# A two-layer graph network: heads and first nodes taken from destinations on the chip, and normalised features made again in layer 2 instead of stored

**Profile.** The page is one execution under the profiler, slowest core; times in us unless marked ns, Lnnn a source line. Parts: engine busy times, 40 slices in busy tenths (PEclk is TensorE's granted clock), DMA queues, the critical chain, the costliest instruction groups (busy, mean ns, idle before and its releaser), DMA issues.

```text
span 1071.1 us, 24234 instructions
## 1 busy us (share of the span) xinstructions
PE 952.1 (89%) x9842; PEld 633.5 (59%) x9842; DVE 700.8 (65%) x1223; ACT 606.0 (57%) x1361; POOL 383.8 (36%) x214
## 2 busy tenths in 40 slices
PE   3676567559979999999999999999999999999995
PEld 2665556546756676666666765555555555555554
DVE  3668768499978999999999993133333333333333
ACT  2999468078868989899888884122222212221222
POOL 3566306547973675655550180001000000000000
PEclk9989988868989999999999999999999999999998
DMA  9999999316651666655556701157777777777710
GB/s 271 351 405 366 341 331 394 106 35 212 213 177 60 220 220 220 212 166 174 167 173 202 229 2 33 40 198 244 241 241 245 245 245 245 245 245 245 245 35 18
DMA packets 210580, 221.06 MB, mean 206 GB/s; under 512 B 7070, under 2 KB 186578, under 8 KB 210331
## 3 DMA queue, kind: packets, MB, share of 16 engines
q1 hardware_dynamic: 196991, 204.22, 56.6%
q0 software_dynamic: 4944, 10.26, 3.0%
q10 hardware_dynamic: 8524, 4.94, 1.5%
HBM read 140.63 MB, written 75.55 MB: 202 GB/s over the span
## 4 chain that ended last, share of the span: by engine, by line
PE 66%; POOL 6%; DVE 4%; ACT 3%; issue 1%; DMA 1%; POOLq 0%
PE dense_p L1620 43%; PE win_p L1612 10%; POOL ql L1281 4%; PE win_p L1708 4%; PE win_p L1716 2%; PE win_p L1699 2%; DVE st L1451 2%; POOL ql L1286 1%; DVE adj_all L1451 1%; ACT uv L1490 1%; PE lin_p L1675 1%; PE win_p L1684 1%; PE lin_p L1637 1%; ACT adj_all L1576 1%; PE code_p L1600 1%
## 5 line engine op out<-in xcount | busy, mean ns | idle before, releaser
L1576 ACT CAST adj_all<-win_p 128x392 f16<-128x392 f32 x784 | 348.2, 497 | 44.8 <-PE win_p L1612 19.6
L1620 PE MATMUL dense_p<-adj_all,g_all 128*128 128x448 f16 x1372 | 364.6, 353 | 0.2 <-ACT adj_all L1576 0.2
L1612 PEld LDWEIGHTS win_p<-adj_all,st 128*128 128x128 f16 x3136 | 214.3, 101 | 138.5 <-DVE adj_all L1451 25.5
L1620 PE MATMUL dense_p<-adj_all,total 128*128 128x448 f16 x1372 | 275.1, 353 | 0.0
L1612 PE MATMUL win_p<-adj_all,st 128*128 128x98 f16 x3136 | 255.7, 212 | 17.5 <-DVE adj_all L1451 12.2
L1451 DVE TENSOR_TENSOR st<-iota_lo,code 128x2048 f16<-128x2048 f16 x196 | 241.9, 1234 | 9.2 <-PE win_p L1612 5.8
L1620 PEld LDWEIGHTS dense_p<-adj_all,total 128*128 128x128 f16 x1372 | 133.0, 98 | 135.3 <-issue 26.6
L1451 DVE TENSOR_TENSOR adj_all<-iota_mv,code 128x1568 f16<-128x1568 f16 x196 | 192.7, 983 | 0.0
L751 PE MATMUL agg_p<-ahot,arows 128*64 128x64 f32 x3240 | 119.4, 240 | 45.2 <-DVE ahot L478 17.0
L751 PEld LDWEIGHTS agg_p<-ahot,arows 128*64 128x64 f32 x3240 | 114.4, 155 | 51.0 <-issue 50.9
L1278 POOL CAST start_i<-start 112x2 int32<-112x2 f32 x12 | 93.7, 7807 | 74.7 <-PE code_p L1600 74.7
(11 more groups left out here) (214 smaller groups left out, 739.2 us busy)
## 6 DMA issues: line engine op xcount, KB each, us to landing
adj_d<-adj_all SPq DMA_DIRECT2D x12, 5488.0 KB, 18.8
adj_all<-adj_d SPq DMA_DIRECT2D x12, 5488.0 KB, 18.5
arows<-in_edge_attr_dram SPq DMA_DIRECT2D x45, 960.0 KB
arows<-in_edge_attr_dram SPq DMA_DIRECT2D x9, 640.0 KB
ql<-h_d SPq DMA_DIRECT2D x14, 224.0 KB, 3.4
uv<-agg SPq DMA_DIRECT2D x28, 112.0 KB, 2.9
h<-in_x_dram SPq DMA_DIRECT2D x4, 768.0 KB
xt<-in_x_dram SPq DMA_DIRECT2D x13, 224.0 KB, 2.8
```

The source lines that it names most:

```text
L1576: nc.scalar.copy(adj[:, b % 2, :, j * GN + k * WN:j * GN + (k + 1) * WN], win_p[:, n % 4, 0:WP * MV].rearrange("p (h d) -> p h d", d=WN)). ...
L1612: ins = nc.tensor.matmul(win_p[:, n % 4, 0:WP * MV] .rearrange("p (h c t) -> p h c t", c=WP, t=PN)[:, :, c, :], st[:, i % 2, k // UW, pair ...
L1620: ins = nc.tensor.matmul(dense_p[:, half, 0:BN], g[:, c, s, :], adj[:, half, c, :], start=(c == 0 and s == 0), stop=(c == HI - 1 and s == 1))
```

**Timings so far.**

| | us |
|---|---|
| three runs | 1064.67, 1071.71, 1074.57 |
| median | 1071.71 |
| the profiled execution | 1072.96 |
| its span, first to last instruction | 1071.1 |
| TensorE busy | 952.1 (89%) |
| VectorE busy | 700.8 (65%) |
| ScalarE busy | 606.0 (57%) |
| GpSimd busy | 383.8 (36%) |
| mean granted clock of TensorE | 0.961 of full |

**Task.**

```python
h = relu(layernorm(x))
deg = segment_sum(ones, dst); dis = rsqrt(max(deg, 1)); norm = dis[src] * dis[dst]
g = relu(segment_sum((h @ W1)[src] * norm, dst) + b1)      # layer 1
g = relu(segment_sum((g @ W2)[src] * norm, dst) + b2)      # layer 2
x = x + (h + g) * 0.5
h = relu(layernorm(x))
agg = segment_sum(edge_attr, dst)                          # 206250 x 64
z = leaky_relu(concat(h, agg, u) @ w1 + c1); z = leaky_relu(z @ w2 + c2)
out = x + z @ w3 + c3
```

**Change tried.**

**Heads.** A head is now every 160th destination within `adst`: 8 in each of 162 rows, so 1296. VectorE copies them out of `adst` (81x16), fills those ahead of the first edge with a large number, and multiplies them by the identity, spread over 81 columns each (`spread`, 81x1296). A matmul of ones with `spread` puts all 1296 into each partition, now into the PSUM of `tp` and `rank_p`, after ScalarE has taken `relT` out of `tp`. ScalarE copies the three parts to `heads_b`. The load `heads_i` and both VectorE copies go. The row fetches use row numbers times 160, less an offset, with a table one element wide.

**First nodes.** `base_i` is made from `base_q` by two small transposes and six small ScalarE copies, and is laid out four to a unit. The two loads go. VectorE reads the three values of a unit with one call instead of three.

**Counts.** ScalarE's activation gives counts in edges at once, so VectorE's last step of them is a plain addition.

**Normalised features.** `h_d` goes: its four stores, its 14 loads (`load_h`) and SP's waits for them. Instead `rstd` and `shift` are transposed (98x128), stored in 49 KB, and loaded behind the weights as `rs_g`; a transpose and one VectorE product by 0.5 give `rs_half`. GpSimd's `add_half` makes h/2 from `xt`: four products and additions of 112x128 with factors by partition, a maximum with 0 of 112x512, then the addition as before.

The diff, cut to its core:

```diff
+BW = 4
...
-SR = 150
-NSR = E // SR
+SR = 160
+RA = AE // SR
+RT = 2 * RA
+NSR = RT * AH
+SKIP = -(-OVER // SR)
+LEAD = SKIP * SR - OVER
...
-        h_d = scratch("h_d", (NP, F), F32)
+        rs_d = scratch("rs_d", (2 * NP,), F32)
...
-            heads_i = sb("heads_i", [1, NSR], I32, pre)
-            heads = sb("heads", [1, NSR], F32, pre)
+            heads = sb("heads", [AH, RT], F32, pre)
+            spread = sb("spread", [AH, RT, AH], F32, pre)
...
+            rs = sb("rs", [P, 2, HI], F32, ph)
+            rstd, shift = rs[:, 0, :], rs[:, 1, :]
+            rsT = sb("rsT", [2 * HI, P], F32, ph)
...
-            base_i = sb("base_i", [1, AT], I32, ph)
+            base_i = sb("base_i", [1, UNITS_A, BW], I32, ph)
...
-            heads_p = agg_p[:, :, :].rearrange("p b n -> p (b n)")
...
+            rank_p = ps("rank_p", [P, 512], ph)
+            norm_p = rank_p[:, 0:1]
+            HEADS = ((0, tp[:, 0, :]), (512, tp[:, 1, :]), (1024, rank_p[:, P:P + NSR - 1024]))
+            rsT_p = rank_p[0:2 * HI, 3 * P:4 * P]
...
-                        out=rows[:, k % (RB * SB), :], out_offset=None, in_=dst.rearrange("(r c) -> r c", c=SR),
+                        out=rows[:, k % (RB * SB), :], out_offset=None, in_=dst.rearrange("(r c) -> r c", c=1),
...
-                    at = [dve.value_load(base_i[0:1, bass.ds((i * AU + k) * AQ + q, 1)], min_val=0, max_val=NP)
-                          for q in range(AQ)]
+                    _, at = nc.values_load_multi_w_load_instructions(
+                        base_i[0:1, bass.ds(i * AU + k, 1), 0:AQ].rearrange("a u q -> a (u q)"),
+                        engines=[mybir.EngineType.DVE], min_val=0, max_val=NP)
...
-                dve.wait_ge(s_heads, 16)
-                nc.vector.tensor_copy(heads[:, :], heads_i[:, :]).then_inc(s_heads_f, 1)
+                ch_h = Chain(dve, s_heads_f)
+                ch_h.link(nc.vector.tensor_copy(heads[:, :].rearrange("q (t k) -> q t k", t=2), adst[:, :, 0:AE:SR]))
+                ch_h.step(nc.vector.memset(heads[0:1, 0:SKIP], ABOVE))
+                ch_h.link(nc.vector.tensor_copy(heads[0:1, SKIP:RA], adst[0:1, 0, LEAD:AE - OVER:SR]))
+                ch_h.step(nc.vector.tensor_tensor(
+                    spread[:, :, :], heads[:, :].unsqueeze(2).to_broadcast([AH, RT, AH]),
+                    ident[0:AH, 0:AH].unsqueeze(1).to_broadcast([AH, RT, AH]), ALU.mult))
...
-                dve.wait_ge(s_base, 32)
                 make_hot(0, 0, 0)
                 make_hot(0, 0, 1)
-                dve.wait_ge(s_heads_p, -(-NSR // 512))
-                nc.vector.tensor_copy(heads_b[:, :], heads_p[:, 0:NSR]).then_inc(s_heads_b, 1)
+                dve.wait_ge(s_base, 2 * AQ)
...
-                with nc.allow_non_contiguous_dma(reason="one element of each row or tile, once"):
-                    act.dma_start(heads_i[:, :], dst.rearrange("(a r c) -> a r c", a=1, c=SR)[:, :, 0]
-                                  ).then_inc(s_heads, 16)
-                    act.dma_start(base_i[:, 1:AT], dst[AE - OVER:E].rearrange("(a t e) -> a t e", a=1, e=AE)[:, :, 0]
-                                  ).then_inc(s_base, 16)
-                    act.dma_start(base_i[:, 0:1], dst[0:1].rearrange("(a e) -> a e", a=1)).then_inc(s_base, 16)
...
-                act.wait_ge(s_heads_b, 2)
+                for f, (a, of) in enumerate(HEADS):
+                    act.wait_ge(s_heads_p, f + 1)
+                    n = min(512, NSR - a)
+                    nc.scalar.copy(heads_b[:, a:a + n], of[:, 0:n]).then_inc(s_heads_b, 1)
+                act.wait_ge(s_small_p, 2)
+                for t in range(2):
+                    for k in range(AQ):
+                        n, q = divmod(2 * k + t, AQ)
+                        nc.scalar.copy(base_i[:, n::2, q], base_p[:, t * AH + k:(t + 1) * AH:AQ]).then_inc(s_base, 1)
+                act.wait_ge(s_halfway, 1)
+                act.wait_ge(s_targets, 3)
+                act.wait_ge(s_heads_b, len(HEADS))
...
-                    if i % 4 == 0:
-                        c = max(k - 3 * TB, 0)
-                        act.wait_ge(s_h, i + 1)
-                        act.dma_start(h_d[c * P:(k + n) * P, :].rearrange("(c p) f -> p c f", p=P), h[:, c:k + n, :]
-                                      ).then_inc(s_h_d, 16)
+                    if i == 7:
+                        act.wait_ge(s_rsT_p, 1)
+                        nc.scalar.copy(rsT[:, :], rsT_p[:, :]).then_inc(s_rsT, 1)
+                        act.wait_ge(s_rsT, 1)
+                        act.dma_start(rs_d.rearrange("(r p) -> r p", p=P), rsT[:, :]).then_inc(s_rs_d, 16)
...
-                    nc.tensor.transpose(last_p[:, t * AH:(t + 1) * AH], arel[:, t, AE - 1:AE], ident[0:AH, 0:AH]
+                    nc.tensor.transpose(last_p[:, t * AH:(t + 1) * AH], arel[:, t, AE - 1:AE], ident[0:AH, 0:AH])
+                    nc.tensor.transpose(base_p[:, t * AH:(t + 1) * AH], base_q[:, t:t + 1], ident[0:AH, 0:AH]
                                         ).then_inc(s_small_p, 1)
 
-                pe.wait_ge(s_heads_f, 1)
-                for a in range(0, NSR, 512):
-                    part = slice(a, min(a + 512, NSR))
-                    nc.tensor.matmul(heads_p[:, part], ones[:, :], heads[:, part], start=True, stop=True
-                                     ).then_inc(s_heads_p, 1)
-                pe.wait_ge(s_heads_b, 2)
+                pe.wait_ge(s_heads_f, 4)
+                pe.wait_ge(s_akept, len(AFILL))
+                for a, to in HEADS:
+                    n = min(512, NSR - a)
+                    nc.tensor.matmul(to[:, 0:n], ones[:, :], spread[:, :, :].rearrange("q r m -> q (r m)")[:, a:a + n],
+                                     start=True, stop=True).then_inc(s_heads_p, 1)
...
+                    elif m == 22:
+                        pe.wait_ge(s_shift, 1)
+                        pe.wait_ge(s_norm, 1)
+                        nc.tensor.transpose(rsT_p[:, :], rs[:, :, :].rearrange("p t c -> p (t c)"), ident[:, :]
+                                            ).then_inc(s_rsT_p, 1)
...
+        rs_half = sb("rs_half", [P, 2, NB * 4], F32)
+        scale_own, scale_next = rs_half[:, 0, 0:HI], rs_half[:, 1, 0:HI]
...
+                    sp.dma_start(rs_g[:, :], rs_d.rearrange("(r p) -> r p", p=GP)).then_inc(s_w, 16)
...
-                def load_h(e):
-                    b, h = TURN[e], e % 2
-                    sp.dma_start(h0[:, h, :, :], h_d[b * BN:(b + 1) * BN, :].rearrange("(k p) f -> p k f", p=GP)
-                                 ).then_inc(small_ready[h], 16)
...
-                        sp.wait_ge(xh_ready, e - 1)
                     load_x(e)
-                    load_h(e)
...
-                    for h in range(2):
-                        sp.wait_ge(turned, NB - 1 + h)
-                        load_h(h)
...
-                    h = e % 2
-                    pool.wait_ge(small_ready[h], 32 * (e // 2 + 1) + (16 if h else 0))
-                    nc.gpsimd.tensor_scalar(out=h0[:, h, :, :], in0=h0[:, h, :, :], scalar1=0.5, scalar2=0.0,
-                                            op0=ALU.mult, op1=ALU.add).then_inc(h_halved, 1)
-                    pool.wait_ge(h_halved, e + 1)
+                    b, h = TURN[e], e % 2
+                    pool.wait_ge(s_c1, 4)
+                    pool.wait_ge(small_ready[h], 16 * (e // 2 + 1) + (16 if h else 0))
+                    for k in range(GN4):
+                        g = b * GN4 + k
+                        nc.gpsimd.tensor_scalar(h0[:, h, k, :], xt[0:GP, h, k, :], rs_half[0:GP, 0, g:g + 1],
+                                                rs_half[0:GP, 1, g:g + 1], ALU.mult, ALU.add).then_inc(h_halved, 1)
+                    pool.wait_ge(h_halved, e * (GN4 + 1) + GN4)
+                    nc.gpsimd.tensor_scalar(out=h0[:, h, :, :], in0=h0[:, h, :, :], scalar1=0.0, scalar2=0.0,
+                                            op0=ALU.max, op1=ALU.add).then_inc(h_halved, 1)
+                    pool.wait_ge(h_halved, (e + 1) * (GN4 + 1))
...
+                    pool.wait_ge(turned, NB)
...
+                    nc.vector.tensor_scalar(rs_half[0:GP, :, :].rearrange("p t g -> p (t g)"),
+                                            lin_p[0:GP, 2, 0:2 * NB * 4], 0.5, None, ALU.mult).then_inc(s_c1, 1)
...
+                    nc.tensor.transpose(lin_p[0:GP, 2, 0:2 * NB * 4], rs_g[:, :], ident[0:2 * NB * 4, 0:2 * NB * 4]
```

More of the change, by code:

```diff
@@ L86 @@
 AROUNDS = -(-NP // AW)
+assert RA * SR == AE and SKIP < RA and 0 < LEAD < SR and 1024 < NSR <= 1408 and NP < ABOVE
 assert OVER % AC == 0 and 0 < OVER < AE and TURNS * AQ * AU == AT and AU % AS == 0
@@ L422, in _ @@
                 nc.gpsimd.memset(cnt[:, HI:HI + 1], float(E)).then_inc(s_targets, 1)
-                nc.gpsimd.memset(half[:, :], NSR / 2.0 - 1.0).then_inc(s_targets, 1)
+                nc.gpsimd.memset(half[:, :], float(SR * NSR // 2 + LEAD - SR)).then_inc(s_targets, 1)
                 nc.gpsimd.memset(qlpad[:, 0:PADC * 2:2], FAR).then_inc(s_pads, 1)
```

(2 more changed lines are left out.)

51 lines of the change are left out of this document (27 added, 24 removed).

**Forecast.** Matmuls bound both layers; before 212 us DMA, then VectorE's sequencer, set the pace. Start -6.0 and reads -10.7 make -16.7: the profiled 1072.96 becomes 1056.3, or 1055.0 us as median; range 1046 to 1068.

**Outcome.** Change in run time: -1.0%.

The changed kernel took 1060.1 us (median of eight executions, 1049.5 to 1062.1), the kernel before 1069.0 us in the eight executions beside it (1064.1 to 1074.7). The ratio is 0.990, with a 95% interval of 0.985 to 0.995. The forecast was 1055.0, range 1046 to 1068: the time lies in the range, but the gain is 8.9 us where 16.7 were worked out.

The account below looks back on a forecast made before the run.

Parts of the forecast that it names:

- The start: From 4 to 11.5 us: single-element loads slow the DMA queues; without them 6.0 us come back, bounds 0 and 8.
- The read: VectorE's units before 212 us: one read of three bases replaces three, saving 0.68 of 1.9 us per unit.
- the gap goes: VectorE's 0.46 us idle between `ahot` and additions vanishes, the remaining 1.2 us of reading being under `ahot`'s 1.53.
- the credit of 10.7 us: VectorE's gaps: 6.2 us from 98 to 140, 3.1 (half) from 140 to 204, 1.4 in the last two units.
- 6 + 6 us earlier: End of first stage: VectorE's shift starts GpSimd's chain this much earlier, so it ends at 192 to 193 us.
- That caps the gain near 19 and costs nothing below that: GpSimd's last step, 207.9 us before, would end at 192 to 193, limiting only a gain near 19 us.
- Stores at zero: From 140 to 190 us: not writing 3.2 MB of `h_d` frees 8 us of queue time, priced 0.
- A: Rival: read of three no quicker, or TensorE and DMA set the pace; only the front gains, 1066 us; chance 0.19.
- C: Rival: GpSimd's code fetch, held 41.3 us, is held longer, TensorE waits; gain gone from 58 us, 1083 from 69; chance 0.04.
- Its reverse: Rival: the hold of GpSimd's code fetch vanishes instead, giving 1046 us; chance 0.05.
- Layer 2: GpSimd's `add_half` gets 0.6 to 2.5 us longer a block, hidden by some 20 us of slack; cost 0.

**Why the prediction was partly right.**

**The start.** Forecast 6.0, cause the loads of single elements. VectorE's first data came 5.3 us earlier, unit 0 was added 5.1 us earlier (23.07 for 28.15), and putting the loads back brings 57 GB/s and a first use 5.1 us later. Right in cause, and in size at the start. At the landmark the loads put back cost 5.5 us in one trace, of which 4.0 appear with the varying round trip. Only from 4 to 6.5 us were the queues slower than forecast (229 GB/s for over 350).

**The read.** The step that failed is "two loads and their steps go, 2 x 0.34 = 0.68 of 1.9 us", and from it "the gap goes". The price of a read of three was taken as that of a read of one; it is 748 ns for 3 x 304, 0.16 us less, and the three register steps stay. With what else the sequencer saves, a unit is 0.24 us shorter, and the gap stays at 0.23. The Trainium skill (Runtime: NRT & Kernel Launch, Instruction fetch mechanics) says some 200 ns per register, also in bulk, of loads from HBM. The trace, with 249 per register from a tile on the chip, is nearer to that than to one price for any read. Of the gaps credited, the 1.85 us of the next to last unit stands in the earlier trace rows as a wait for TensorE, not for the reads.

Yet the credit of 10.7 us was nearly right, by two errors that offset each other. From 206.3 us (three reads, no wait for the root) to 197.0 (one read, root early) are 9.3 us. The saving per unit was taken nearly three times too large, and the units too few: credit was given for 26, those after 140 us by half because of TensorE's clock. An estimate with 34 units, from unit 20 on, by 0.24 us gives 8.2.

**The missing wait.** The forecast moved VectorE forward and let ScalarE's chain come "6 + 6 us earlier" with it. It didn't ask what VectorE itself would wait for. ScalarE's last recount doesn't hang on VectorE's shift but on GpSimd's fetches, and these became slower by the same edit that made VectorE faster. Counting began 3.3 us earlier and the last recount began 1.8 us later (127.6 for 125.8). So VectorE, whose unit 31 came 10.7 us earlier, met a root that came 1.8 us later. That is the 4.4 us wait, and 4.5 us come back when the root is moved. The sentence "That caps the gain near 19 and costs nothing below that" was wrong for this reason: GpSimd's last step ended at 198.9, not at 192 to 193.

**Stores at zero.** "8 us of queue time that nobody waited for" was wrong. They are worth 4 us in the changed kernel, and with them in place the read and the early root together gained 1.6 us at the landmark in the kernel before. The rows showed a last store of 2.77 us for the issue alone, on an engine whose chain ended 2 us ahead of VectorE's.

**The sum.** Taken out of the changed kernel one at a time, the start is worth 5.5, the read 5.0 and the stores 4.0, together 14.5 for the 11.2 to 11.4 that the second part came earlier. Each is from one trace, and the round trip of 4.8 us for 2.3 is in the first and the third. The medians of the upper groups of times give 3.8, 4.4 and 3.9, on chips on which the kernel before differs by 1 to 2 us. They needn't add up, since two chains (VectorE's units; ScalarE and GpSimd) must both end before the second part begins. In the first trace of the changed kernel GpSimd's last step ends last (198.9 us, VectorE's last addition 196.9); in each of the three with a part taken out it is VectorE's last addition (201.2 to 202.7, GpSimd 0.7 to 2.8 us ahead of it). The forecast's 16.7 was the sum of one chain without its new wait.

**The rivals.** A's size (1066) missed, but its mechanism, a read that isn't quicker, was the nearest to what happened to the read. C (its "block 3" is block 4, counted from 0) took the 41.3 us hold for the cause of TensorE's wait and let it grow with the earlier begin; it was 41.29 and 41.30 us with the stage 11 us earlier. The wait needs a second hold as well, 15.6 us on the copy, which comes or not in the same kernel; with the first hold cut to 4.9 us there was no wait in three traces, although the copy was held 30 us. Its reverse, 1046 "if the hold vanishes", is what the first trace after (1049.5) looks like; with the wait taken out by design and the root early it is 1050.

**Layer 2.** Priced 0, and 0 it was. GpSimd's four products take 444 ns each (median), TensorE's dense matmuls 363.1 and 275.1 us in all as before, and no wait of TensorE for GpSimd stands in the rows of the second layer.

**What to carry to other kernels.**

When an edit makes one engine run ahead, list every wait on that engine in the stretch and ask of each releaser whether it comes earlier too; here one did not, and it took a quarter of the forecast's gain. A helper engine whose instructions are held by the busy one can become slower by exactly the edit that takes gaps out of it, so look at its mean duration before and after, not only at the busy engine. A small round trip through memory in the order of a busy engine cost it between 0.2 and 5.5 us in these traces; three units of distance made the time lower and steadier.

**What the runs showed of the hardware.**

- A read of registers by VectorE's sequencer is priced mostly by register: 304 ns for one and 748 ns for three in one instruction, both from a tile of first nodes in one partition.
- GpSimd's indirect DMA took 0.95 us free and 2.23 us when begun 0.1 us into a VectorE operation of 1.53 us on two float32 tiles. In step with it, the slow form repeats.
- Back to back float16 operations of VectorE (1.21 and 0.96 us each) held one instruction of GpSimd for 41.3, 30 or 15.6 us, through many operations; at other moments a copy ran between them in 0.97 us. The 41.3 us ended, in the traces looked at for it, as VectorE ran three small float32 operations. What decides in the other cases is open.
- The issue of a store of features from ScalarE took 0.38 us in most cases and 2.1 to 10.0 us for the last one or two of the four, and the engine stood meanwhile. A DMA share above 1 doesn't decide it: 0.38 us was also measured with a share of 1.06 in the 2 us before. What does is open.
- In the first layer, after TensorE had been idle for 6.4 us, its granted clock was 0.50 (1.2 GHz) from 300 to 306.6 us, and 1.00 in the trace without that wait.
- A wait for a small round trip (a store of 24.5 KB and a load of it) was 0.2 to 5.5 us in thirteen traces of kernels with the same step. Why it varies is open.
